# A two-layer graph-attention kernel: batch-1 row loads wait for one batch less, and first-layer work is reordered

**Profile.** One profiled execution on the slowest core, in us unless ns is written; L12 is line 12 of the kernel. 1 busy time (PEld: TensorE's weight loads), 2 busy tenths in 40 slices (PEclk: granted clock), 3 DMA queues, 4 the chain that ended last, 5 costly groups with the idle time before them and its releaser, 6 DMA issues.

```text
span 692.1 us, 24879 instructions
## 1 busy us (share of the span) xinstructions
PE 587.1 (85%) x10612; PEld 563.9 (81%) x10612; DVE 600.8 (87%) x1018; ACT 564.6 (82%) x651; POOL 238.5 (34%) x270
## 2 busy tenths in 40 slices
PE   3668798998997877687996997997997997997994
PEld 3558798898886777587996997997997997997992
DVE  2975878988997689768999999999999999999974
ACT  3856976786683699749999999999999999899900
POOL 5000301220220219713453453453453453454411
PEclk9989999999998989888999999999999999999997
DMA  6700033023106121143224324224224224224011
GB/s 234 210 1 1 1 92 94 21 73 93 44 20 188 35 94 36 31 154 98 91 74 152 96 96 125 96 97 124 96 97 130 99 88 145 100 84 141 2 39 56
DMA packets 57074, 61.35 MB, mean 89 GB/s; under 512 B 5776, under 2 KB 47760, under 8 KB 56976
## 3 DMA queue, kind: packets, MB, share of 16 engines
q1 hardware_dynamic: 39200, 50.90, 23.3%
q10 hardware_dynamic: 17776, 8.95, 4.7%
HBM read 50.66 MB, written 8.65 MB: 86 GB/s over the span
## 4 chain that ended last, share of the span: by engine, by line
DVE 28%; PE 28%; ACT 26%; issue 13%; DMA 2%; DVEq 1%; SPq 0%; ACTq 0%; POOL 0%
ACT C L583 14%; PE HH L1306 6%; DVE Pt L814 5%; ACT Pt L543 5%; DVE C L954 5%; PE OUT L1306 5%; DVE Hm L964 4%; PE HH L1308 3%; PE OUT L1170 3%; DVE Sb L993 3%; PE OUT L1308 2%; DVE yout L1026 2%; DVE stats L819 1%; DVE xp L866 1%; ACT Rb L535 1%
## 5 line engine op out<-in xcount | busy, mean ns | idle before, releaser
L583 ACT ACTIVATE C<-srow,cmpq 128x1024 uint8<-128x1024 f32 x368 | 384.0, 1134 | 13.5 <-DMA srow<-es_scratch 12.8
L964 DVE SCALAR_TENSOR_TENSOR Hm<-C,Gt 128x2048 int32<-128x2048 int32 x64 | 151.0, 2359 | 11.7 <-PE OUT L1308 8.2
L1306 PE MATMUL HH<-V,Hm 128*128 128x102 bf16 x2048 | 146.0, 215 | 0.0
L1306 PE MATMUL OUT<-V,Hm 128*128 128x102 bf16 x2048 | 144.7, 214 | 0.0
L1170 PE MATMUL OUT<-hA,Pt 128*128 128x129 f32 x1024 | 128.9, 282 | 6.8 <-DVE hp L838 6.8
L1170 PEld LDWEIGHTS OUT<-hA,Pt 128*128 128x128 f32 x1024 | 124.2, 197 | 8.7 <-issue 6.4
L954 DVE TENSOR_SCALAR C<-srow,cmpq 128x1024 uint8<-128x1024 f32 x144 | 126.1, 920 | 4.9 <-DMA srow<-es_scratch 4.7
L461 POOL TENSOR_TENSOR V<-xp,BD 128x272 f32 (+1 forms) x64 | 46.7, 730 | 208.3 <-DVE Hm L964 208.3
L1306 PEld LDWEIGHTS HH<-V,Hm 128*128 128x128 fp8e4 x2048 | 115.1, 100 | 0.1
L1306 PEld LDWEIGHTS OUT<-V,Hm 128*128 128x128 fp8e4 x2048 | 114.0, 99 | 0.2
L1308 PE MATMUL HH<-V,GtN 128*128 128x51 bf16 x2048 | 96.7, 188 | 0.0
(11 more groups left out here) (199 smaller groups left out, 729.7 us busy)
## 6 DMA issues: line engine op xcount, KB each, us to landing
srow<-es_scratch SPq DMA_DIRECT2D x64, 512.0 KB, 3.9
xin<-in_x_dram SPq DMA_DIRECT2D x8, 512.0 KB, 6.1
Pt<-in_adj_dram SPq DMA_DIRECT2D x8, 512.0 KB, 5.5
xres<-in_x_dram SPq DMA_DIRECT2D x8, 512.0 KB, 5.3
xres<-x_scratch ACTq DMA_DIRECT2D x8, 512.0 KB, 6.9
x_scratch<-x1b SPq DMA_DIRECT2D x7, 512.0 KB, 3.8
out_dram<-yout ACTq DMA_DIRECT2D x7, 512.0 KB, 3.7
cmpq<-cmps SPq DMA_DIRECT2D x16, 32.0 KB, 3.7
```

The source lines that it names most:

```text
L583: last = a.activation(C[h % NC][:, c, :], srow[h % 4][:], ACT.Sigmoid, scale=STEEP, bias=cmpq[h // 4][:, h % 4, 0, c:c + 1])
L964: v.scalar_tensor_tensor(Hm[h % 2][:].rearrange("p t n -> p (t n)").bitcast(I32), C[h % NC][:].rearrange("p t n -> p (t n)").bitcast(I32), ...
L1306: mm(o, Hm[h % 2][:, c, t * P:(t + 1) * P], hi[:, c, :], start=False, stop=False)
```

**Timings so far.**

- time, median of 3 runs: 692.84 us (689.46 to 693.65)
- profiled execution, its own time: 693.91 us
- its span in the profile: 692.1 us
- busy: TensorE matmul: 587.1 us (85%)
- busy: VectorE: 600.8 us (87%)
- busy: ScalarE: 564.6 us (82%)
- busy: GpSimd: 238.5 us (34%)
- chain that ended last: DVE 28%, PE 28%, ACT 26%, issue 13%, DMA 2%

**Computes.**

```python
# layer 0, one head, per batch
h = x @ W
e = leaky_relu(h @ a1 [:, None] + h @ a2 [None, :], 0.2)
x = layernorm(x + elu(softmax(where(A, e, -9e15)) @ h))
# layer 1, 8 heads of 16 features, per batch
xp = einsum("bnd,hdf->bhnf", x, W1)
e = leaky_relu(xp @ a_src [..., None] + xp @ a_dst [..., None, :], 0.2)
e = e + softplus(beta) * log(A + 1e-6)
x = layernorm(x + concat_heads(softmax(where(A, e, -big)) @ xp) @ W_out.T)
```

**Change tried.** The accumulators of even and odd heads of layer 1 trade places, and TensorE's wait for the last layer-0 output to be read moves from head 0 to head 1. SyncE loads batch 1's rows once seven batches have bounds, the others once all eight have. In the set-up, VectorE takes batch 1's maximum and terms before chunk 5 of the first scores, and its sums move into step 0, as does ScalarE's copy of h. In steps 0 and 1 the negated mask is made behind the input copy. In step 6 the spread of `m8` moves behind the last output tile. Amid the first heads of layer 1, the last batch's normalisation and the copy of its transposed x1 each come one head earlier on ScalarE.

```diff
--- before.py
+++ after.py
@@ -192,7 +192,7 @@
             return [(XT[:].rearrange("p (k n) -> p k n", k=2)[:, :, 0:3 * w].rearrange("p k (t w) -> p k t w", w=w), 0, 6),
                     (OUT[:, 2, 0:2 * w].rearrange("p (t w) -> p t w", w=w), 6, 8)]
 
-        acc = [OUT[:, 0:2, :], HH[:, 0:2, :]]
+        acc = [HH[:, 0:2, :], OUT[:, 0:2, :]]
         OPb = [HH[:, 2, :], OUT[:, 2, :]]
 
         def third(t, w):
@@ -372,8 +372,11 @@
             for h in range(4, H):
                 load_row(0, h)
             sp.wait_ge(es_st, 16 * (BS - 1))
+            sp.wait_ge(cmp_ok, BS - 1)
+            for h in range(H):
+                load_row(1, h)
             sp.wait_ge(cmp_ok, BS)
-            with sp.Fori(1, BS - 1) as b:
+            with sp.Fori(2, BS - 1) as b:
                 for h in range(H):
                     load_row(b, h)
             sp.wait_ge(es_st, 16 * BS)
@@ -610,17 +613,16 @@
                     copy_es(b - 1)
                     return
                 score_terms(b + 1, 1 - q)
-                between = {}
-                if not is_first(b):
-                    between[ACT_H] = lambda: copy_h(b + 1, 1 - q)
+                between = {ACT_H: lambda: copy_h(b + 1, 1 - q)}
+                if not is_first(b):
                     between[ACT_ELU] = lambda: elu(b - 1)
                 if not before(b, 2):
                     between[ACT_X1T] = lambda: copy_x1T(b - 2)
                 scores(b + 1, 1 - q, between)
+                if not (isinstance(b, int) and b >= BS - 2):
+                    copy_xT(b + 2, q)
                 if before(b, 2):
                     negate_mask(b * 4, b * 4 + 4)
-                if not (isinstance(b, int) and b >= BS - 2):
-                    copy_xT(b + 2, q)
                 if not is_first(b):
                     normalise(b - 1, 1 - q)
                 if not before(b, 2):
@@ -640,7 +642,6 @@
             mask_copy(2)
             score_terms(0, 0)
             scores(0, 0, {4: lambda: copy_xT(1, 1)})
-            copy_h(1, 1)
             act.wait_ge(gt_ok, NT - MA)
             act.wait_ge(gta_ok, MA)
             act.wait_ge(w_ok, 1)
@@ -669,9 +670,9 @@
                         if h == T_FINISH:
                             elu(BS - 1)
                             tables(BS - 2)
-                        if h == T_X1T + 2:
+                        if h == T_X1T + 1:
                             normalise(BS - 1, 1)
-                        if h == H - 1:
+                        if h == H - 2:
                             copy_x1T(BS - 1)
                             act.dma_start(x1_t[BS - 1], x1b[:]).then_inc(x1_st, 16)
                     if isinstance(b, int) and b == 1:
@@ -926,8 +927,8 @@
                     tables(b - 1)
                     return
                 between = {}
-                if not is_first(b):
-                    front_sums(b + 1, 1 - q)
+                front_sums(b + 1, 1 - q)
+                if not is_first(b):
                     between[DVE_FIN] = lambda: finish(b - 1, 1 - q, half + q - 1)
                 if not before(b, 2):
                     between[DVE_PROJ] = lambda: proj(b - 2)
@@ -977,9 +978,9 @@
 
             def front_second():
                 front_max(1)
-                front_sums(1, 1)
-            scores(0, 0, {5: empty_rows, 7: front_second})
-            front_terms(1)
+                empty_rows()
+                front_terms(1)
+            scores(0, 0, {5: front_second})
             l0_steps(dve, step)
             kl = Links(dve, k_lnk, 3)
             tl = Links(dve, t_lnk, 1)
@@ -1240,13 +1241,15 @@
                 if not before(b, 2):
                     transpose_es(b - 2)
                 products(b, q, PE_FRONT, PE_MAX)
-                if not before(b, 2):
-                    spread_m8(b - 2)
                 if ahead:
+                    if not before(b, 2):
+                        spread_m8(b - 2)
                     spread_max(b + 2)
                 products(b, q, PE_MAX, NT)
                 if ahead:
                     spread_s1(b + 2)
+                else:
+                    spread_m8(b - 2)
 
             pe.wait_ge(w_ok, 1)
 
@@ -1285,7 +1288,6 @@
             l0_steps(pe, step)
 
 
-            pe.wait_ge(out_rd, BS)
             pe.wait_ge(gtn_ok, 2)
 
             def head(b, h):
@@ -1331,6 +1333,7 @@
             def l1_batch(b):
                 for h in range(1, H):
                     if is_first(b) and h == 1:
+                        pe.wait_ge(out_rd, BS)
                         pe.wait_ge(es_ok, BS - 1)
                     head(b, h)
                     if is_first(b):
```

**Effect.** The kernel now needs 2.8% less time.

The changed kernel took 674.22 us in the median of 4 runs (669.87 to 675.09), the kernel before beside it 693.25 us. The ratio is 0.9718, with a 95% interval of 0.9682 to 0.9754. The profiled execution took 675.09 us; its span is 673.3 us, 18.8 us under that of before.

What follows compares the result with a forecast made beforehand. The prediction took the engines' waits for each other, at the start and where layer 1 begins, as what the change acts on: 692.8 - 7 (start) - 8 (layer 1 entry) = 678 us, range 671 to 686 us.

Steps and rivals of the forecast that it cites:

- the entry to layer 1: Start of layer 1: copy one comparison (about 6 us) earlier, row asks for no bounds; VectorE gains 10.4 us, 8 us counted.
- the start of layer 0: Set-up and first steps of layer 0: earlier Rb and TensorE's input-copy waits, overlapping in part, 7 us together, passed on.
- The discount: Start of layer 1: 8 us counted, as ScalarE can't run over four heads past VectorE's masks and TensorE's heads limit both.
- The negated mask: Start of layer 0: the input copy no longer stands behind it, so TensorE's two waits, 5.1 us, should mostly go.
- The set-up: Before layer 0's steps: batch 1's maximum starts at 35.31 instead of 38.89 us, so Rb comes near 39.5 us, 5 us earlier.
- the late transposes: Start of layer 0: TensorE can start batch 0's products without these in front of them; no separate size given.
- The spread of m8: The later spread, counted with the other accumulator for head 0: worth under 1 us either way.
- The other accumulator: Head 0 of layer 1, counted with the later spread: worth under 1 us either way.

**Why the prediction was right, and where its sum was not.**

The forecast was 678 us, in a range of 671 to 686 us, with 0.88 for faster by over 1%; the kernel took 674.2 us against 693.3 us. The main cause is the entry to layer 1, as forecast: with its two edits alone (batch 1's rows asking for seven bounds, and ScalarE's normalisation and copy one head earlier) the kernel took 679.9 us, 13.4 of the 19 us. The forecast's sum was 7 us for the start of layer 0 and 8 us for this entry, 15 us; it was short, mostly in the second term.

**The entry to layer 1: mechanism right, size too small.** The forecast said that the waits there are one chain (ScalarE's late copy of the transposed x1, TensorE's projection, VectorE's bounds, the row load behind them), that VectorE gains 5.7 + 4.7 = 10.4 us, and took 8 us for it, because ScalarE can't run more than four heads past the masks and TensorE's heads limit both. With both entry edits alone the stretch from the opening of layer 1 to the first normalised tile fell by 12.7 us, in the changed kernel by 11.7 us. The discount was the mistake: in the changed kernel ScalarE waits for no mask in layer 1, and a third wait on VectorE, 1.5 us for TensorE's spread of the last batch's maximum, went too, as TensorE was no longer 6.3 us late: 5.7 + 4.7 + 1.5 = 11.9 us.

**Whose wait counts.** ScalarE waited longest, 12.8 us. With the row loads alone it came 12.9 us earlier through this stretch, and the kernel was only 5.2 us faster, about VectorE's row wait of 4.7 us. The rest of ScalarE's lead was lost again: in the heads behind it ScalarE waited 12.7 us, in five places, for TensorE's transposes of the finished batches, where before it had waited 3.4 us in two. The Trainium skill, in "Perfetto Trace Analysis", section "Identifying the Most-Contended Engine", advises to optimise the engine of highest occupancy first, and in "Optimization Strategy" to look for the gaps on it, in the stretch of interest. Over the whole kernel before, that is VectorE of the two (600.8 against 564.6 us busy), and its gap agrees with the gain. But from 350 to 650 us, in layer 1's loop, it is ScalarE (296.6 against 292.4 us), whose 12.8 us overstate the gain of the row loads more than twofold. With two engines full within 2% of each other, the busy time doesn't say whose gap counts.

**The negated mask: right, but in other places.** The forecast counted TensorE's waits for the input copy, 5.1 us in two, as mostly gone, and 0.2 us of them are left. With the set-up as before and the mask behind the copy, the two steps took 1.5 us and 4.5 us less than before, 6.0 us in all. With the early set-up, the negation put back ahead of the copy cost nothing in step 0, where ScalarE has 4.3 us of idle time for it, and 4.5 us in step 1: a wait of 3.5 us and 1.7 us of matmuls drawn out behind it, less the 0.7 us that the changed kernel waits there in two short pieces. That kernel took 677.4 us, 3.2 us more than the changed one. In it the granted TensorE clock was 0.72 in the 6 us behind the wait and 1.00 in the changed kernel from 78 to 84 us, the levels of 1.2 and 2.4 GHz mixed against 2.4 GHz throughout. The Trainium skill, "TensorE: Matmul & The Clock Gate", section "What's actually happening", says that activity is what releases the slower clock; the trace agrees, with 16 matmuls in 2.76 us behind the idle time and 1.95 us without it.

**The set-up: this step of the forecast failed.** It said that batch 1's Rb, the exponential that opens ScalarE's chunks, comes 5 us earlier and that this lead is passed on, 7 us together with the mask. The Rb did come 5.6 us earlier, measured from the first Rb. But with the set-up alone put back as it was (maximum and terms behind chunk 6 again, the sums and the copy of h before step 0) the kernel took 673.5 us, no slower than the changed one, and by the Rb of batch 2 only 1.3 us of the lead were left. What the forecast took for the limit, the late transposes in front of TensorE's products of batch 0, did move away; but TensorE also needs the last of VectorE's eight chunks of that batch. Counted from the first chunk, that one ended at 12.1 us instead of 12.6 us, as the sums that moved out made room for the terms that moved in. So TensorE waited 2.6 us for it and began 2.7 us earlier (12.2 us behind the first chunk instead of 14.9 us), and its first two output tiles ran at a granted clock of 0.58 from 43 to 50 us, mostly the level of 1.2 GHz (3.8 and 3.1 us instead of 3.2 and 2.0 us), which took 1.7 us back. Then the front of batch 2 waits for TensorE, not for ScalarE.

The two edits also overlap more than forecast. From the first Rb to that of batch 2, 42.7 us before, of the two the mask's edit alone gives 1.5 us, the set-up's alone 2.8 us and both together 2.8 us; in the step behind it the mask gives 4.5 us with either set-up. The 7 us for the start of layer 0 came out at 7.3 us by luck: the set-up gave 1.3 to 2.8 us where 5 were counted, and the mask 4.5 to 6.0 us where some 2 us were left for it.

**The spread of m8: too small.** The forecast gave it, with the other accumulator, under 1 us. In step 6 it took 2.3 us out of the stretch, because the last output tile no longer stands behind TensorE's 3.1 us wait for VectorE's table maximum. With it put back the time was 673.1 us against 674.2 us, so that its share of the end time isn't shown.

**The other accumulator: as forecast, by reading alone.** TensorE began head 0 at 239.2 us and head 1 at 246.9 us, but then waited 5.6 us for VectorE's sum of head 0 before head 2, where before it had waited 4.1 us. Head 2 came 8.2 us earlier than before, exactly VectorE's lead at that point (its sum of head 0 began at 256.6 instead of 264.8 us), so the swap added nothing there. It wasn't tried by itself. With the entry's two edits and the old accumulators, the stretch from the opening of layer 1 to the first normalised tile took 98.9 us; in the four kernels that have the new ones as well it took 98.9 to 99.9 us.

**What was given back.** The loop of layer 1 took 310.3 us instead of 308.8 us in the profiled runs. Across the four kernels with the old accumulators it was 308.8 to 310.3 us, across the four with the new ones 308.5 to 310.3 us, so this is not put down to the change.

**What to carry to other kernels.**

When several engines stand in the same stall, count the waits on the engine whose order the others follow, here VectorE's 5.7 + 4.7 us, and not the longest wait, which may belong to an engine that loses its lead again at the next wait. Before a lead at one landmark is carried into the sum, look at everything that the consumer needs next: a maximum that brought batch 1's exponential 5.6 us earlier was worth 1.3 us a step later, because TensorE also needs the last chunk of batch 0, which came only 0.5 us earlier. A long operation of no urgency belongs behind the copy that feeds another engine, and a wait of TensorE can cost more than its length, here 3.5 us of waiting and some 1.7 us of slower matmuls.

**What was not expected of the hardware.**

The price of the slower TensorE clock was not the same in two profiled runs of the same instructions. In step 0 of the changed kernel, behind 2.6 us of waiting, the first tile of 16 matmuls took 3.8 us and the second 3.1 us, against 1.95 us at the full clock, so that of a start 2.7 us earlier 1.0 us was left at the third tile. The kernel that differs only in the spread of m8 in step 6 is the same there and waited 2.5 us: its first tile took 3.8 us and its second 2.1 us, at a granted clock of 0.66 over both instead of 0.55. In the profiled runs the same code took up to 1.8 us more or less over the loop of layer 1, which is why effects of 1 to 2 us were read in their own stretch of the trace and not from the time.
